# Peaks of w and of the first chunk of x summed across partitions on TensorE, and the order of the splits changed, in a graph layer

### What does this kernel compute?

```python
type_sum = adj @ x
attn_a = sigmoid(concat([type_sum, x]) @ Wa.T + ba)     # attn_b alike with Wb, bb
attn_b = sigmoid(concat([type_sum, x]) @ Wb.T + bb)
h = x @ W_sa
scores = (h @ a_sa[0, :256])[:, None] + (h @ a_sa[0, 256:])[None, :]
e = where(adj != 0, exp(-leaky_relu(scores, 0.01)), 0.0)
x_a = (e / (sum(e, axis=1) + 1e-05)) @ h
x_b = adj @ (x @ W_gcnb) + b_gcnb
out = layernorm(x + sigmoid(attn_a * x_a + attn_b * x_b))
```

### What does the change do?

The peak of w is taken in two halves, each as its half lands by a DMA of its own, and the peak of x's first chunk by VectorE in place of ScalarE. TensorE multiplies these per-partition peaks by a 128x128 matrix of ones, which leaves their sum over the partitions on every partition, in PSUM; VectorE reads the scales' arguments from there. A sum takes the place of a maximum, and `RDOWN` is changed to suit. Twelve zero matmuls run ahead of that, and five behind it. The first stage uses seven PSUM banks in turn (six before). VectorE makes `r_down` ahead of x's third low part, and the fourth chunk's split is done behind the first two evictions (`r_hi` 0 and 1, `r_lo` 0 and 1). The small columns are taken behind `r_lo` 5 (8 before), the exponents behind `r_lo` 7 (9 before); the columns' high part is written by ScalarE, their low part by one instruction of VectorE, and constants used late are made after the exponentials of block 0. The block-0 `att` products wait for all `r_lo`. GpSimd no longer reduces w and the first chunk, and waits for an `adj` load two loads later instead of one.

```diff
+SMALL_AFTER = 3
 S6_AFTER = 8
-ROW_AFTER = 10
-WARM = 16
+COLS_AFTER = 5
+EXPO_AFTER = 7
+ROW_AFTER = 11
+WARM = 12
+BRIDGE = 5
...
-RDOWN = 2.0 ** -21
+RDOWN = 2.0 ** -14
...
-        r_banks = [*att, *gcn[2:]]
+        r_banks = [att[0], att[1], gcn[0], gcn[2], gcn[3], att[2], att[3]]
+        sum_x, sum_w = gcn[2][:, 0:1], gcn[3][:, 0:1]
+        v_cols = gcn[1][:, 0:2 * KT]
+        sl_turn = gcn[1][0:JT, 0:P]
...
                 nc.gpsimd.partition_all_reduce(top_x[:, c:c + 1], peaks_x[:, c:c + 1], P,
-                                               MAXABS).then_inc(top_x_done, 1)
-
-            pool.wait_ge(peak_w_done, 1)
-            nc.gpsimd.partition_all_reduce(top_w[:, 0:1], peaks_w[:, 0:1], P, MAXABS).then_inc(top_w_done, 1)
-            top_of_x(0)
+                                               MAXABS).then_inc(top_x_done[c], 1)
+
             top_of_x(1)
             load_adj(0)
             top_of_x(2)
             top_of_x(3)
+            load_adj(1)
             pool.wait_ge(peak_6_done, 1)
-            nc.gpsimd.partition_all_reduce(top_w[:, 1:2], peaks_w[:, 1:2], P, MAXABS).then_inc(top_6_done, 1)
-            load_adj(1)
+            nc.gpsimd.partition_all_reduce(top_w[:, 1:2], peaks_w[:, KT:KT + 1], P, ADD).then_inc(top_6_done, 1)
...
             landed(0)
...
-            landed(2)
...
                 load_adj(n)
-                landed(n - 1)
-            landed(NB * NG - 1)
+                landed(n - 2)
+            for n in range(NB * NG - 2, NB * NG):
+                landed(n)
...
-            act.dma_start(w_f[:], w_rhs).then_inc(w_loaded, 16)
-            sum_of_x(0)
+            for k in range(KT):
+                act.dma_start(w_f[:, k, :], w_rhs[:, k, :]).then_inc(w_loaded[k], 16)
             act.wait_ge(scale_w_set, 1)
             for k in range(KT):
...
             sum_of_x(3)
             x_high(2)
             act.wait_ge(v_done, 1)
-            nc.scalar.copy(w6[:, :, 4:6], gcn[0][:, 0:2 * KT].rearrange("p (k c) -> p k c", k=KT))\
-              .then_inc(v_copied, 1)
-            x_high(3)
...
 
             act.wait_ge(r_down_set, 1)
             for t in range(JT):
                 act.wait_ge(r_done, t + 1)
                 nc.scalar.activation(halves(r_hi, t), r_bank(t), ACT.Copy, scale=down(t)).then_inc(rh_done, 1)
-                if t == S6_AFTER + 2:
+                if t == 1:
+                    x_high(3)
+                if t == COLS_AFTER + 1:
+                    act.wait_ge(rscale_set, 1)
+                    act.wait_ge(s6_copied, NC)
+                    nc.scalar.activation(r_hi[:, :, G0 + D:G0 + D + 2], s6[:, :, 0:2], ACT.Copy,
+                                         scale=rscale[:]).then_inc(r_cols, 1)
+                if t == EXPO_AFTER + 1:
                     act.wait_ge(expo_set, 1)
                     nc.scalar.activation(q[:], s6[:, :, 4], ACT.Exp, bias=expo_q[:], scale=-LEAK).then_inc(q_done, 1)
                     nc.scalar.activation(cap[:], expo_c[:], ACT.Exp).then_inc(cap_done, 1)
                 if t == ROW_AFTER:
                     act.wait_ge(sl_turned, 1)
-                    nc.scalar.copy(sl_rows[:], gcn[0][0:JT, 0:P]).then_inc(sl_in_rows, 1)
...
             def scale_of_x(c):
-                dve.wait_ge(top_x_done, c + 1)
-                scale_of(scale_x[:, c:c + 1], top_x[:, c:c + 1]).then_inc(scale_x_set[c], 1)
+                dve.wait_ge(top_x_done[c], 1)
+                scale_of(scale_x[:, c:c + 1], top_x[:, c:c + 1] if c else sum_x).then_inc(scale_x_set[c], 1)
+
+            def peak_of_w(k):
+                dve.wait_ge(w_loaded[k], 16)
+                nc.vector.tensor_reduce(peaks_w[:, k:k + 1], w_f[:, k, :], AX.X, ALU.max,
+                                        apply_absolute_value=True).then_inc(peak_w_done, 1)
...
-            dve.wait_ge(w_loaded, 16)
-            nc.vector.tensor_reduce(peaks_w[:, 0:1], w_f[:], AX.XY, ALU.max,
-                                    apply_absolute_value=True).then_inc(peak_w_done, 1)
+            peak_of_w(0)
+            peak_of_x(0)
+            peak_of_w(1)
             scale_of_x(0)
+            dve.wait_ge(top_w_done, 1)
+            scale_of(scale_w[:, 0:1], sum_w).then_inc(scale_w_set, 1)
             dve.wait_ge(scale_x_set[0], 1)
             nc.vector.tensor_scalar(x_hi[:, cols(0)], x_t[:, cols(0)], scale_x[:, 0:1], None,
                                     ALU.mult).then_inc(xh_done[0], 1)
-            dve.wait_ge(top_w_done, 1)
-            scale_of(scale_w[:, 0:1], top_w[:, 0:1]).then_inc(scale_w_set, 1)
             w_low(0)
             w_low(1)
             x_low(0)
             scale_of_x(1)
             peak_of_x(2)
+            nc.vector.tensor_copy(top_x[:, 0:1], sum_x)
+            nc.vector.tensor_copy(top_w[:, 0:1], sum_w).then_inc(sums_kept, 1)
+            dve.wait_ge(sums_kept, 1)
             x_low(1)
             scale_of_x(2)
-            x_low(2)
             scale_of_x(3)
             link(nc.vector.tensor_reduce(top_x[:, NC:NC + 1], top_x[:, 0:NC], AX.X, ALU.max))
             link(scale_of(scale_x[:, NC:NC + 1], top_x[:, NC:NC + 1]))
             nc.vector.tensor_scalar(r_down[:], top_x[:, 0:NC], scale_x[:, NC:NC + 1], RDOWN / XTOP, ALU.mult,
                                     ALU.mult).then_inc(r_down_set, 1)
-            x_low(3)
-            dve.wait_ge(v_loaded, 16 * 3)
-            dve.wait_ge(v_copied, 1)
-            nc.vector.tensor_reduce(peaks_w[:, 1:2], w6[:], AX.XY, ALU.max,
-                                    apply_absolute_value=True).then_inc(peak_6_done, 1)
-            dve.wait_ge(top_6_done, 1)
-            link(scale_of(scale_w[:, 1:2], top_w[:, 1:2]))
-            link(nc.vector.tensor_scalar(w6_hi, w6[:], scale_w[:, 1:2], None, ALU.mult))
-            nc.vector.scalar_tensor_tensor(out=w6_lo, in0=w6[:], scalar=scale_w[:, 1:2], in1=w6_hi,
-                                           op0=ALU.mult, op1=ALU.subtract).then_inc(w6_split, 1)
-            nc.vector.tensor_scalar(unscale[:], top_x[:, NC:NC + 1], top_w[:, 0:1], UNSCALE, ALU.mult, ALU.mult)
-            nc.vector.tensor_scalar(unscale_z[:], top_x[:, NC:NC + 1], top_w[:, 1:2], UNSCALE, ALU.mult, ALU.mult)
-            nc.vector.tensor_scalar(unscale6[:], top_x[:, 0:NC], top_w[:, 1:2], 1.0 / (XTOP * XTOP), ALU.mult,
-                                    ALU.mult)
-            link(nc.vector.tensor_scalar(rscale[:], scale_x[:, NC:NC + 1], scale_w[:, 1:2], RDOWN, ALU.mult, ALU.mult))
+            x_low(2)
...
+            def small_peak():
+                dve.wait_ge(v_loaded, 16 * 3)
+                dve.wait_ge(v_copied, 1)
+                nc.vector.tensor_reduce(peaks_w[:, KT:KT + 1], w6[:], AX.XY, ALU.max,
+                                        apply_absolute_value=True).then_inc(peak_6_done, 1)
+
+            def small_split():
+                dve.wait_ge(top_6_done, 1)
+                link(scale_of(scale_w[:, 1:2], top_w[:, 1:2]))
+                link(nc.vector.tensor_scalar(w6_hi, w6[:], scale_w[:, 1:2], None, ALU.mult))
+                nc.vector.scalar_tensor_tensor(out=w6_lo, in0=w6[:], scalar=scale_w[:, 1:2], in1=w6_hi,
+                                               op0=ALU.mult, op1=ALU.subtract).then_inc(w6_split, 1)
+                nc.vector.tensor_scalar(rscale[:], scale_x[:, NC:NC + 1], scale_w[:, 1:2], RDOWN, ALU.mult,
+                                        ALU.mult).then_inc(rscale_set, 1)
+                link(nc.vector.tensor_scalar(unscale6[:], top_x[:, 0:NC], top_w[:, 1:2], 1.0 / (XTOP * XTOP),
+                                             ALU.mult, ALU.mult))
...
-                link(nc.vector.tensor_scalar(u_f[:], s6[:, :, 0:2], rscale[:], None, ALU.mult))
-                link(nc.vector.tensor_copy(r_hi[:, :, G0 + D:G0 + D + 2], u_f[:]))
-                nc.vector.tensor_tensor(r_lo[:, :, G0 + D:G0 + D + 2], u_f[:], r_hi[:, :, G0 + D:G0 + D + 2],
-                                        ALU.subtract).then_inc(r_cols, 1)
-                dve.wait_ge(misc_loaded, 16 * 3)
-                for c in range(2):
-                    nc.vector.tensor_scalar(zc[:, :, c], s6[:, :, 2 + c], zbias[:, c:c + 1], None, ALU.add)
+
+            def low_columns():
+                dve.wait_ge(r_cols, 2)
+                nc.vector.scalar_tensor_tensor(out=r_lo[:, :, G0 + D:G0 + D + 2], in0=s6[:, :, 0:2], scalar=rscale[:],
+                                               in1=r_hi[:, :, G0 + D:G0 + D + 2], op0=ALU.mult,
+                                               op1=ALU.subtract).then_inc(r_low_cols, 1)
...
-                if t == S6_AFTER:
+                if t == 0:
+                    small_peak()
+                if t == 1:
+                    small_split()
+                    x_low(3)
+                if t == COLS_AFTER:
                     small_columns()
-                if t == S6_AFTER + 1:
+                if t == EXPO_AFTER:
                     exponents()
-                if t == S6_AFTER + 2:
+                if t == EXPO_AFTER + 1:
```

(64 more changed lines are left out.)

### What does the profiler show before the change?

One profiled execution on the slowest core, in us unless ns is written; L12 is line 12 of the kernel. 1 busy time (PEld: TensorE's weight loads), 2 busy tenths in 40 slices (PEclk: granted clock), 3 DMA queues, 4 the chain that ended last, 5 costly groups with the idle time before them and its releaser, 6 DMA issues.

```text
span 190.9 us, 4046 instructions
## 1 busy us (share of the span) xinstructions
PE 174.0 (91%) x1465; PEld 139.0 (73%) x1465; DVE 144.6 (76%) x306; ACT 119.4 (63%) x206; POOL 19.9 (10%) x34
## 2 busy tenths in 40 slices
PE   7439849999999999999999999999999999999960
PEld 2115315448888888788888888888888888888850
DVE  0267786968999557097997877889968497999783
ACT  2146634359994474676954979497295949908331
POOL 0014030002122122000004000000400000040121
PEclk9958978999999999999999999999999999999995
DMA  5935069038999999884000200000020000002011
GB/s 163 391 93 91 19 107 217 10 109 208 181 169 185 173 198 161 167 278 165 0 5 0 110 0 0 0 0 0 0 110 3 0 0 3 2 0 88 27 55 55
DMA packets 5646, 16.92 MB, mean 89 GB/s; under 512 B 1264, under 2 KB 2048, under 8 KB 5504
## 3 DMA queue, kind: packets, MB, share of 16 engines
q0 software_dynamic: 2304, 8.39, 24.9%
q1 hardware_dynamic: 3184, 7.82, 11.5%
q10 hardware_dynamic: 144, 0.52, 0.9%
HBM read 23.01 MB, written 2.11 MB: 132 GB/s over the span
## 4 chain that ended last, share of the span: by engine, by line
PE 79%; DVE 7%; ACT 4%; issue 4%; DMA 3%; POOL 1%; POOLq 0%; DVEq 0%
PE gcn L871 14%; PE gcn L873 14%; PE att L881 14%; PE att L883 14%; PE att L887 14%; PE att L812 6%; DMA w_f<-in_w 3%; ACT r_hi L387 2%; PE gcn L812 1%; DVE x_parts L513 1%; ACT x_parts L361 1%; ACT w_hi L373 1%; DVE peaks_w L541 1%; POOL top_x L304 1%; ACT x_parts L366 1%
## 5 line engine op out<-in xcount | busy, mean ns | idle before, releaser
L881 PE MATMUL att<-r_hi,f_hi 128*128 128x257 f16 x256 | 61.5, 273 | 0.0
L883 PE MATMUL att<-r_lo,f_hi 128*128 128x256 f16 x256 | 61.4, 272 | 0.0
L871 PE MATMUL gcn<-r_hi,adj 128*128 128x258 f16 x256 | 60.0, 273 | 0.3 <-ACT x_parts L403 0.3
L873 PE MATMUL gcn<-r_lo,adj 128*128 128x258 f16 x256 | 59.8, 272 | 0.0
L487 DVE SCALAR_TENSOR_TENSOR f<-f,cap,adj 128x512 f32<-128x512 f32 x64 | 45.2, 746 | 17.6 <-ACT f L342 17.2
L887 PE MATMUL att<-r_hi,f_lo 128*128 128x257 f16 x256 | 44.4, 273 | 0.0
L496 DVE TENSOR_TENSOR f_lo<-f,f_hi 128x1024 f16<-128x1024 f32 x32 | 39.0, 1220 | 5.0 <-ACT f_hi L349 4.3
L342 ACT ACTIVATE f<-sl_wide,expo_b 128x512 f32<-128x512 f32 (+1 forms) x64 | 42.4, 713 | 0.0
L349 ACT CAST f_hi<-f 128x1024 f16<-128x1024 f32 x32 | 33.1, 1035 | 11.1 <-PE att L887 6.8
L871 PEld LDWEIGHTS gcn<-r_hi,adj 128*128 128x128 f16 (+1 forms) x256 | 24.9, 97 | 4.0 <-issue 0.6
L887 PEld LDWEIGHTS att<-r_hi,f_lo 128*128 128x128 f16 x256 | 24.9, 97 | 3.5 <-DVE f_lo L496 0.3
(11 more groups left out here) (107 smaller groups left out, 136.8 us busy)
## 6 DMA issues: line engine op xcount, KB each, us to landing
adj<-in_adjT POOLq DMA_DIRECT2D x16, 512.0 KB, 5.3
x_r<-in_xrows SPq DMA_DIRECT2D x1, 2048.0 KB, 7.7
out_dram<-x_r SPq DMA_DIRECT2D x3, 512.0 KB, 2.7
x_t<-in_xT SPq DMA_DIRECT2D x2, 512.0 KB, 6.7
sl_wide<-sl_dram SPq DMA_DIRECT2D x1, 768.0 KB, 5.1
x_t<-in_xT SPq DMA_DIRECT2D x1, 640.0 KB, 8.2
w_f<-in_w ACTq DMA_DIRECT2D x1, 512.0 KB, 5.2
out_dram<-x_r SPq DMA_DIRECT2D x4, 128.0 KB, 1.8
```

Source lines behind the costliest of these rows:

```text
L871: nc.tensor.matmul(gcn[it][:, 0:GC], a, r_hi[:, jt, G0:RC], start=(jt == 0), stop=False, skip_group_check=True)
L873: return nc.tensor.matmul(gcn[it][:, 0:GC], a, r_lo[:, jt, G0:RC], start=False, stop=(jt == JT - 1), skip_group_check=True)
L881: nc.tensor.matmul(att[it][:, 0:HC], f, r_hi[:, jt, 0:HC], start=(jt == 0), stop=False, skip_group_check=True)
L883: nc.tensor.matmul(att[it][:, 0:D], f, r_lo[:, jt, 0:D], start=False, stop=False, skip_group_check=True)
```

### How fast was the old version?

| what | value |
|---|---|
| median of 3 runs | 192.81 us (191.83 to 194.65) |
| the profiled execution's own time | 192.92 us |
| span of the profile | 190.9 us |
| TensorE busy (matmul) | 174.0 us, 91% of the span |
| VectorE / ScalarE / GpSimd busy | 144.6 / 119.4 / 19.9 us |
| chain that ended last, by engine | PE 79%, DVE 7%, ACT 4%, issue 4%, DMA 3%, POOL 1% |
| first zero matmul / first matmul of x by w | 1.19 us / 12.55 us |
| first matmul of `adj` by `r` | 43.05 us |

### What was expected?

The prediction took the second stage as bound by TensorE, so an earlier first product of adj by r counts: 192.8 minus 7.5 is 185.3, plus 0.7 for new waits gives 186.0 us, range 183.0 to 189.5.

### What happened to the run time?

Change in run time: -4.1%.

The changed kernel takes 184.61 us (median of 4 runs, 184.30 to 184.86) where the kernel before takes 193.73 us beside it (191.83 to 194.67): a ratio of 0.959, 95% interval 0.954 to 0.964. Executions fall into a fast and a slower state, and the ratio is taken over the fast ones of both kernels, so that it is not the quotient of the two medians. The two profiled executions took 192.92 and 184.86 us, 8.1 us apart; the changed one has a span of 182.8 us.

A forecast was written before the change was run, and what follows sets the result against it.

The forecast's parts named there:

- The frame: Second stage, bound by TensorE: hardly touched, so what counts is how much earlier than 43.05 us adj by r starts.
- 0.7 us added for new waits: Whole kernel: an allowance of 0.7 us for new waits, added to 185.3 us to give 186.0 us.
- From there VectorE sets the pace: First stage from the first eviction at about 18.5 us: VectorE is the limit, adj products begin 7 to 8 us earlier.
- its terms, 18.5, 12 and 6.5: First eviction at about 18.5 us, sixteen r_lo 12 us, last split, small columns and exponents about 6.5 us more.
- about 3 us sooner: Head: small TensorE products replacing GpSimd's reduction of w's peak, with halved peaks, start x by w about 3 us sooner.
- another 1 to 2 us: Head: TensorE leaves 5.4 us of idle at half clock; zeros up to the data should save 1 to 2 us.
- Chunk 1 comes only about 1 us sooner: Second chunk of x: GpSimd's 2.35 us perhaps belong to its first call wherever it stands, leaving about 1 us gained.
- The other side: Column's DRAM trip, tied to tile 11, stays late; TensorE drains its lead, waits some 8 us; near 195 us; slower 0.04.

### Why was the prediction right, and where its steps were off?

The forecast was 186.0 us, range 183.0 to 189.5; the kernel took 184.61 us.

**The main cause.** The time is set by TensorE's stream from the first product of x by w to the end, and the change makes that stream start sooner and run without a gap. By the two traces the first product with adj moved from 42.89 to 34.65 us, 8.2 us, and the stage behind it kept its length (148.0 and 148.2 us). Of the 8.2 us, 2.3 are the earlier start of x by w (12.55 to 10.24 us), 3.5 the wait for r_lo that is gone, and about 2.1 half of the 4.3 us that TensorE spends less at half clock (6.8 us before, 2.5 us after); they add up to 7.9, and 0.3 us is left unassigned. With the early reductions of w and of x's first chunk alone put back on GpSimd (one load of w, no zeros behind) the kernel took 188.11 us, 3.5 more; with the old order of splits and evictions and six banks alone put back it took 190.91 us, 6.3 more.

**The frame held: what is won ahead of the first product with adj arrives at the end.** The forecast put that product 7 to 8 us earlier than 43.05 us; by the timeline it had started at 42.89 us, and it came 8.2 us earlier. Of the 0.7 us added for new waits none came: from its first product of x by w to 60 us TensorE waited for nothing.

**"From there VectorE sets the pace", said of the stretch behind the first eviction, was wrong.** The forecast summed sixteen r_lo and the last splits to an end of the twelfth, for which the products with adj wait, at 35.5 us and of the last at 38 us (its terms, 18.5, 12 and 6.5, add up to 37.0); they ended at 32.5 and 36.3 us. The first eviction started at 17.66 in place of 18.5 us, r_lo in a row start 0.66 us apart (three take 2.07 us) where 0.748 was counted, and the last split, the small columns and the exponents took 5.2 in place of 6.5 us. TensorE, which never waited, set the start of the products with adj at 34.65 us. Ten zero products (2.15 us) put into TensorE's stream cost 2.5 us, three more instructions of r_lo's size on VectorE, behind the tenth r_lo, 0.4 us. That the sum came out near the right place is luck: VectorE's end was put 3.0 us too late, and TensorE's own stream, which the forecast did not add up, happened to reach the products with adj at 34.65 us, 0.85 us ahead of the 35.5 that stood for VectorE's end. The two engines are nearly level there: VectorE was busy 19.8 of the 21.9 us in which TensorE had no gap.

**The start, "about 3 us sooner", was 2.3.** Taking w's peak in halves did not bring w sooner: the whole w had landed at 6.0 us, the first half now lands at 5.5 and the second at 7.7 us, behind which the scale waits. One load of w with the sums on TensorE was not run.

**Zeros up to the data, "another 1 to 2 us", held at the low end.** Without the five zeros behind the sums the kernel took 1.1 us more (185.74 us), and TensorE ran about 4.5 us at half clock behind its first product in place of 2.5. The zeros do not keep the clock up: with them the granted clock was at half from about 9.2 to 12.6 us, without them from about 8.0 to 14.9 us. So the slow stretch is shorter, and part of it passes before there is real work. Each is one traced execution; in four other kernels with the same zeros and the same start the clock was back between 12.1 and 13.7 us. The Trainium skill, page "TensorE: Matmul & The Clock Gate", section "Wait — 56ns, not 53.3ns?", gives 426.7 ns from start to start of 512-column products at the low level and 215.7 ns at the high one; the traces agree, with four products of the changed kernel from 10.24 to 11.95 us (0.43 us each) and the ten added zeros from 25.64 to 27.79 us (0.215 us each).

**"Chunk 1 comes only about 1 us sooner", said of the second chunk, was wrong: 2.4 us.** The forecast thought that the 2.35 us ahead of GpSimd's first reduction perhaps go with its first call wherever it stands. In the changed kernel the first reduction starts 0.13 us after its operand is done (11.60 to 11.73 us) and the chunk's high part at 13.02 in place of 15.42 us. With the two early reductions put back the gap was there again, and the reduction began at 9.63 us. The Trainium skill, page "GPSIMD Engine Reference", section "2.1 Instruction dispatch", says that the first call to a freshly loaded kernel pays for loading code, about 6 us that no row shows. The traces show 2.35 us behind an operand that is ready at about 7.25 us and no such cost behind one that comes at 11.6 us; that the gap is the loading of code is not shown.

**The other side did not come.** The forecast's way to about 195 us was a trip of one column through DRAM that stays late, so that TensorE runs out of its lead and waits. The trip did move up: its row copy from 38.09 to 31.34 us and the first exponential from 43.68 to 36.99 us, and TensorE came out of its lead of eight tiles without a wait.

**Head and middle are worth more together.** The new head (the sums on TensorE and the zeros) was worth 2.0 us with the old order and six banks (192.89 to 190.91), and 3.5 us with the new order. With the old order TensorE started 2.1 us sooner than before, but waited 4.0 us in place of 3.5 for the first r_lo, and ran 5.5 us in place of 3.3 at half clock behind it. These lengths are of one execution each, of 191.80 us where the median is 190.91, so how much each of them takes back is not shown.

### What carries over to other kernels?

When the long stage is bound by one engine, count what that engine loses ahead of it: late start, waits, and the half-clock stretch that a long wait leaves behind (here 3.3 and 5.5 us behind waits of 3.5 and 4.0 us). Work queued ahead of the first eviction (here a last split and a small chain on VectorE, 3.3 us) holds up the whole stream, because a bank is used again only once it is evicted; moved behind the first evictions it made TensorE wait for nothing. To name the engine that sets the pace, add a known piece of work to each engine in turn and see which one moves the end, and see in the waits whether that engine could set the pace elsewhere.

### What did the runs show of the hardware that was not expected?

- GpSimd's first reduction began at 9.59 and 9.63 us where its operand had been ready since about 7.25 us, and without delay where the operand came at 11.6 us. Whether GpSimd was not ready before about 9.6 us, or loaded something that later idle time hid, stays open.
- After a wait of 4.0 us the granted clock was at half for 5.5 us, after one of 3.5 us for 3.3 us, and after one of 0.5 us it stayed at 1.00 (one execution each).
- Of two loads of half of w on the same queue the second ended at 7.7 us, where one load of all of it ended at 6.0 us.
- The same five zeros behind the sums took 1.24 to 2.29 us in kernels that agree up to there; where they took 2.29 us the first product started at 11.09 us in place of 10.18, but the clock was back at full speed at about 12.1 us in place of 13.7.
- `r_lo` instructions that stand in a row on VectorE overlap: each is listed with 0.745 us, and three take 2.07 us.
